# Products of the identity in TensorE's pauses among the first batch's projections

**Profile.** How to read it: one execution, slowest core, us unless ns; L and a number is a source line. 1 busy time by engine, 2 the same in 40 slices (tenths; PEclk the granted TensorE clock), 3 DMA queues, 4 the chain that set the end, 5 groups by cost and what they waited for, 6 DMA issues and landing times.

```text
span 206.8 us, 8172 instructions; the slowest of 8 cores (202.1 to 206.8 us)
## 1 busy us (share of the span) xinstructions
PE 195.8 (95%) x3720; PEld 121.8 (59%) x3720; DVE 68.3 (33%) x188; ACT 79.6 (38%) x316; POOL 35.2 (17%) x45
## 2 busy tenths in 40 slices
PE   7589999999998899999999999999999999999991
PEld 7367777786786567566556556556646546433331
DVE  3654677234729422333223124113214113200000
ACT  2121447766571753333333333333333333333330
POOL 2216579930000110201102001101100200200000
PEclk9857999999999999999999999999999999999999
DMA  4999500000000000001000000001000000000000
GB/s 116 240 325 234 108 5 0 0 3 0 5 3 3 0 6 3 3 3 29 3 3 29 3 5 29 3 3 30 3 3 29 3 3 29 3 3 27 3 0 25
DMA packets 5714, 6.85 MB, mean 33 GB/s; under 512 B 496, under 2 KB 5168, under 8 KB 5680
## 3 DMA queue, kind: packets, MB, share of 16 engines
q1 hardware_dynamic: 5392, 6.19, 11.3%
q10 hardware_dynamic: 288, 0.14, 0.3%
HBM read 5.28 MB, written 1.05 MB: 31 GB/s over the span
## 4 chain that ended last, share of the span: by engine, by line
PE 90%; DMA 2%; DVE 2%; ACT 2%; issue 1%; SPq 0%; DVEq 0%; ACTq 0%
PE unit L889 33%; PE unit L1093 12%; PE bank L838 6%; PE bank L726 5%; PE bank L714 5%; PE unit L749 4%; PE unit L768 4%; PE bank L896 4%; PE unit L920 4%; PE bank L735 4%; DMA x_in<-in_x 2%; PE unit L931 2%; PE bank L882 2%; PE bank L693 2%; PE unit L772 1%
## 5 line engine op out<-in xcount | busy, mean ns | idle before, releaser
L889 PE MATMUL unit<-packed 128*32 128x192 f32 (+3 forms) x510 | 111.5, 313 | 0.0
L465 ACT ACTIVATE yu<-unit 64x4 f32<-64x4 f32 x255 | 43.6, 171 | 84.3 <-PE unit L1093 84.3
L1093 PEld LDWEIGHTS unit<-yu,packed 128*32 128x32 f32 x1020 | 36.8, 108 | 58.1 <-ACT yu L465 50.1
L1093 PE MATMUL unit<-yu,packed 128*32 128x4 f32 x1020 | 59.2, 183 | 0.1
L889 PEld LDWEIGHTS unit<-packed 128*32 128x32 f32 x510 | 42.6, 110 | 0.0
L838 PE MATMUL bank<-v_aug,probs_exp 128*32 128x33 f32 x896 | 31.6, 202 | 0.0
L341 POOL TENSOR_TENSOR rstd<-rstd,minus_half 128x1 f32<-128x1 f32 x8 | 4.4, 554 | 115.9 <-DVE rstd L624 115.9
L504 DVE TENSOR_REDUCE neg_max<-unit 128x4 f32<-128x1024 f32 x16 | 18.9, 1220 | 4.2 <-PE unit L749 3.7
L838 PEld LDWEIGHTS bank<-v_aug,probs_exp 128*32 128x32 f32 x896 | 19.8, 110 | 0.2 <-issue 0.2
L397 ACT ACTIVATE probs_exp<-unit 128x1024 f32<-128x1024 f32 x16 | 15.8, 1023 | 5.9 <-PE unit L772 5.9
L920 PE MATMUL unit<-packed,oT 128*32 128x128 f32 x224 | 12.3, 281 | 0.0
(11 more groups left out here) (119 smaller groups left out, 200.5 us busy)
## 6 DMA issues: line engine op xcount, KB each, us to landing
x_in<-in_x SPq DMA_DIRECT2D x4, 256.0 KB, 8.2
resid<-in_x SPq DMA_DIRECT2D x4, 256.0 KB, 10.5
out<-out_sb SPq DMA_DIRECT2D x8, 128.0 KB
c_in<-in_ctx SPq DMA_DIRECT2D x3, 256.0 KB, 8.6
packed<-in_pack SPq DMA_DIRECT2D x1, 736.0 KB, 10.8
wkv<-in_wkvT SPq DMA_DIRECT2D x2, 256.0 KB, 7.4
wq<-in_wqT SPq DMA_DIRECT2D x1, 256.0 KB, 6.9
prob_in<-in_ctxb_2048x SPq DMA_DIRECT2D x1, 256.0 KB, 8.1
```

The lines of the kernel that those rows point to most:

```text
L465: act.activation(yu[0:S, t // TO, :, t % TO], z_bank, ACT.Silu).then_inc(y_ready, 1)
L889: pe.matmul(clock_bank[:, 0:columns], aT2[:, 0:HD], woT[:, 0, 0:columns], start=True, stop=True, tile_position=(0, P - HD))
L1093: z = pe.matmul(z_bank[HD * i:HD * i + HD], aT2[:, HD * i:HD * i + HD], yu[:, (t - 1) // TO, :, (t - 1) % TO], start=True, stop=True, tile ...
```

**Old kernel.**

- time, median of 3 runs: 208.68 us (207.26 to 208.97)
- the profiled execution's own time; span of its slowest core (7): 208.57 us; 206.8 us
- spans of cores 0 to 7: 202.5, 204.2, 202.1, 202.7, 202.6, 202.2, 203.0, 206.8 us
- mean granted clock of cores 0 to 7: 0.997, 0.989, 0.998, 0.995, 0.995, 1.000, 0.998, 0.974
- PE busy on core 7: 195.8 us, 95% of the span
- chain of waits that ended last (core 7): PE 90%, DMA 2%, DVE 2%, ACT 2%
- the 22 records of the 11 products of the identity (core 7): 4.34 us; the last eight of them 1.19 us
- PE idle ahead of the first transposes, core 7, core 1, core 4, core 5: 1.57, 1.18, 0.67, 0.56 us

**Reference program.**

```python
x = _layernorm(builder_state, g1, beta1)
base_n = _layernorm(base_state, g1, beta1)
x = residual + _mha(x, base_n, W_qkv, b_qkv, W_o, b_o)
residual = x
xn = _layernorm(x, g2, beta2)
U = (xn @ W_in.T + b_in) @ Bmat
def step(s, u_t):
    s = jax.nn.silu(s @ A.T) + u_t
    return (s, s)
_, states = jax.lax.scan(step, zeros, U.transpose(1, 0, 2))
x = residual + jnp.einsum('tbs,sh->bth', states, Cmat)
return x + (program_probs.mean(axis=1) @ W_prog.T + b_prog)[:, None, :]
```

**Modification.** The products of the identity write to `unit[2]` instead of `bank[0]`. Two more of them stand at the head of the list (13 instead of 11), and nine more stand at three places in it: three ahead of `keys(0)`, four ahead of `queries(0)`, two ahead of `project_values(0)`. Each follows a group of transposes directly, without a wait of its own, and nothing reads what it writes.

```diff
             def raise_clock(n):
 
                 for _ in range(n):
-                    pe.matmul(bank[0][:, 0, 0:P], ident[:], ident[:], start=True, stop=True)
+                    pe.matmul(unit[2][:, 0, 0:P], ident[:], ident[:], start=True, stop=True)
...
             pe.wait_ge(consts_pool, 2)
-            raise_clock(11)
+            raise_clock(13)
             context_transposed(0)
+            raise_clock(3)
             keys(0)
             x_transposed(0)
+            raise_clock(4)
             queries(0)
             context_transposed(1)
+            raise_clock(2)
             project_values(0)
             scores(0, 0)
             keys(1)
```

**Predicted.** TensorE was taken to bound the kernel, the slowest core setting the time. Span 206.8 less 3.7 for the clock fall plus 0.2 for added products gave 203.3, with 1.8 outside the span 205.1 us; forecast 205.2, between 203.9 and 208.0 us.

**Effect.** New time over old: 0.988, so faster.

The kernel after takes 205.67 us (median of 4 runs, 205.12 to 205.84), beside 208.0 us (median of 4 runs, 207.26 to 208.97) for the kernel before on the same chip: a ratio of 0.988, interval 0.984 to 0.993. The ratios in this document leave out executions more than 1.5% above the fastest of their kernel (on the later chips that takes out most of those of before in which one core was at half clock for long), the median times are of all executions, and the counts and median spans leave out one of 217.76 us, in which a whole die was at a clock of 0.84.

What follows compares the result with a forecast made beforehand.

Steps and rivals of the forecast that it cites:

- The mechanism: TensorE, slowest core: core 7's clock falls to 1.2 GHz at about 8.4 us after pauses of 1.57 and 0.81 us.
- the sum: Slowest core: 206.8 - 3.7 + 0.2 = 203.3 us of span, with 1.8 us between span and time 205.1 us.
- That the fall costs time which nothing gives back: Core 7: keys and queries lose 3.56 us together, transposes some tenths; PE, busy for 95% of the span, regains nothing.
- The start of the sum: Core 7's profiled span of 206.8 us, from which 3.7 us for the clock fall was subtracted.
- The end of the sum: Span of 203.3 us predicted after the change, before adding the 1.8 us between span and time.
- The price of the nine products among the projections: Ahead of keys, queries and values: about 0.9, 1.2 and 0.6 us against pauses of 0.81, 1.00, 0.62; together 0.2 us late.
- a dearer figure: Product of the identity at the warm-up average of 0.39 us instead of about 0.30 us; up to 1.2 us late.
- The ranking of pauses by length: Ahead of first transposes: core 7 paused 1.57 us and fell, core 1 1.18 us and fell briefly, core 5 0.56 us, kept its clock.
- The way to the other side: Late input leaves about 1 us pause, clock falls, nine fillers at twice the price delay projections: about 210.5 us; slower 0.08.

**Why the prediction was right: the clock was held, from a start of smaller falls.**

The forecast was 205.2 us, between 203.9 and 208.0 us, with 0.70 for faster by over 1%; the kernel took 205.67 us against 208.0 us, a ratio of 0.988 (0.984 to 0.993). The mechanism held: a slowest core that had lost its clock, and products of the identity in TensorE's pauses that keep it. The size of the gain was missed: it was 2.3 us where the sum took off 3.5 us (206.8 less 203.3 us), as its start was 0.6 us too high and its end 0.6 us too low. The sum itself comes to 205.1 us, 0.1 us below the forecast.

**The main cause** is the granted clock of TensorE behind the first pauses. In 40 of 43 later executions of the kernel before some core had fallen from 2.4 to 1.2 GHz, counted by a mean granted clock below 0.994, and in 35 of the 43 the slowest core was such a core; in the trace the fall came between 8.0 and 8.5 us on the slowest core. In the kernel after none of 32 core spans shows a fall. That idle time lets the clock fall, and not how late the inputs land, was shown by a pair of kernels with the same wait for a load ahead of the first transposes, which left a pause of 2.60 to 4.24 us in the profiled execution: left empty, 30 of 32 core spans fell and the time was 210.0 us; filled with products of the identity, none of 80 fell and the time was 208.09 us. The Trainium skill, "TensorE: Matmul & The Clock Gate", section "What's actually happening", says that "the default state is throttled, and activity releases the throttle"; by that rule idle time should lose the clock and products should keep it, and the pair agrees, with its 30 of 32 against 0 of 80.

A part of the gain stays open. In 7 of the 43 executions of before the slowest core took 205.2 to 205.8 us at a mean clock of 0.999 or 1.000, so the recorded clock shows no fall on it; no core of the kernel after took longer than 204.0 us. No trace of such a core was kept.

**That the fall costs time which nothing gives back** was right. On the slowest profiled core keys and queries took 3.75 us each instead of 1.97 us. Over many executions a core without a fall spanned 202.5 us, one with a short fall 204.3 us and one with a long fall 207.0 us.

**The start of the sum was too high.** The prediction subtracted 3.7 us from the span of the profiled execution, 206.8 us, which was one with a long fall (keys and queries both slow). That execution took 208.57 us, where the median on its chip was 208.0 us. Only 14 of the 43 later executions had a long fall; in 21 the slowest core had a short one, worth 1.8 us (204.3 less 202.5) and seen in the trace over the keys alone, and in 8 it had none.

**The end of the sum was too low.** It put the slowest core at 203.3 us; the median over the four executions of the kernel after is 203.85 us. In the profiled execution the inputs' landing makes it up: on the slowest core, without any fall, VectorE waited 1.62 us for the context of batch 1, moved x late, and TensorE stood for 0.77 us ahead of the queries; without that pause the 204.0 us would be about 203.2 us, which is an estimate. The other three executions have no trace.

**The price of the nine products among the projections was given as 0.2 us, with up to 1.2 us by a dearer figure (its own rows give 1.1 us); the trace shows next to none.** Three of them took 0.83 us, four 1.06 us and two 0.61 us at full clock, and all lie inside waits. From the last transpose's start to the keys it was 1.08 us with them and without them, and from the queries' start to the values' start 3.03 us with them (core 0 after) against 3.02 us without (core 5 before). Cores without a fall had a median span of 202.5 us before and 202.7 us with either part of the change on the same chip; cores with late inputs, which used to fall, are now among them, so those 0.2 us cannot be put down to the products.

**The ranking of pauses by length failed.** The prediction read a pause of 0.56 us ahead of the first transposes as safe and 1.18 us as enough for a fall. With only the nine products among the projections a core idled 1.50 us there and kept its clock; with only the two more products at the head two cores idled 0.88 and 0.89 us there, both followed by 0.81 us more, and one of them fell. With a wait for the query weights forced there, one core idled 2.26 us without a fall. Length moves the odds and does not decide the single case. The Trainium skill, on the same page and in the same section, calls the window over which activity is watched "free-running", so that it does not start with the kernel. A pause that falls differently against it from core to core would fit those two cores, and no run here varied that alone, so this stays an explanation that was not tested.

**Which part of the change did it** is not fully settled; either group of products, with the new target, is nearly enough. With only the two more products at the head the kernel took 204.92 us and 1 of 80 core spans fell; with only the nine among the projections it took 205.09 us and 2 of 80 fell, both against 207.32 us of before on the same chip. Whether both together are better than either is not shown: 0 of 32 is too few to tell from 1 or 2 of 80, and the whole change was timed on another chip. The new target, an idle unit instead of a bank that the next transposes write, is in both of these kernels and was not tried by itself, so its share is not ruled out by them. The kernels with the same wait empty and filled all have the new target, and there the idle time alone made the difference, 30 of 32 falls against none of 80.

**The way to the other side** that was named, a fall in spite of the products with the products at twice the price, did not occur in the four executions of the kernel after. With the wait of 2.60 to 4.24 us forced and left empty the clock did fall with the nine products in place, and three of them took 1.49 instead of 0.83 us.

**What to carry to other kernels.**

On several cores, look at the granted clock of each core in the first tens of microseconds: one core that loses its clock sets the time, and a mean of 0.974 was 4.5 us here. Here waits of 0.6 to 1.0 us for another engine were filled with products into an idle PSUM tile at no cost that the trace shows; these must end before the awaited data is there. Judge such a change by counts over many executions, as the fall is a matter of odds: the single profiled execution showed 206.8 us where the slowest core of before had a median of 205.3 us over 43 executions.

**What the hardware showed that was not expected.**

A pause of over 2 us can pass without a fall. Besides the 2.26 us above, core 6 of the kernel before stood 2.12 us ahead of the queries, and its granted clock was 1.00 in every window to 20 us:

```profile
12.39 1.97 PE L726 MATMUL bank<-xnT,wq 128*128 128x256 f32 x8 [2.12 <-DVE xnT L530]
```

At the start of the kernel the granted clock reads 1.00 and the products run at half pace. From the timeline of core 7 before, the first nine records and the last eight of the head:

```profile
1.51 2.29 PE L673 MATMUL bank<-ident 128*128 128x128 f32 x9 [1.51 <-POOL ident L300]
...
4.66 1.19 PE L673 MATMUL bank<-ident 128*128 128x128 f32 x8
```

That is 0.25 us for a record at first and 0.15 us at the end. Behind the pauses, six records took 1.49 us (0.25 us each) where the granted clock read 0.50, and 0.83 us (0.14 us each) where it read 1.00. So the column did not show the first microseconds at 1.2 GHz; before its first change, go by the products' own pace.

By that pace the clock does not rise at the same time on every core. On core 7 it had risen by 4.66 us. On core 2 before, the first transposes still took 0.42 us and the last 0.27 us, all at a granted clock that reads 1.00:

```profile
6.38 0.42 PE L693 MATMUL bank<-ident,c_in 128*128 128x128 f32 x1
6.59 0.42 PE L693 MATMUL unit<-ident,c_in 128*128 128x128 f32 x1
6.80 0.32 PE L693 MATMUL bank<-ident,c_in 128*128 128x128 f32 x1
6.96 0.27 PE L693 MATMUL unit<-ident,c_in 128*128 128x128 f32 x1
```
